# Local attention: inverse norms of q and k by clamp and power on GpSimd instead of logarithm and exponential on ScalarE

### What is the reference?

```python
def l2norm(t):
    return t / jnp.maximum(jnp.linalg.norm(t, axis=-1, keepdims=True), 1e-12)

q, k, v = jnp.split(x @ Wqkv, 3, -1)              # 16 heads of 64
q = l2norm(q) * qs
k = l2norm(k) * ksc
q = q * cos * scale + rotate_half(q) * sin * scale
k = k * cos / scale + rotate_half(k) * sin / scale
out = local_attention(q, k, v)                    # window of 32 and the one before
x = out @ Wo + x
x = ffn_layer(shift_tokens(x), ...) + x
```

### What does the change do?

The square sums get two buffers. GpSimd clamps them to between 1e-24 and 3e38 as soon as they are there, ahead of its addition, and after the addition raises the 8 clamped sums per token to the power -0.5, elementwise against a tile filled with -0.5. ScalarE's Ln and Exp of the 8 sums go away, and so does the clamp of the inverse norms. GpSimd's wait for the transposes of two units before moves ahead of the addition, and VectorE's sum of squares gets a wait for the clamp of two units before.

```diff
-            def log_norms(l, w, tile):
-                act.wait_ge(sq_sum, units(l, w, tile))
-                act.activation(lnss[:], ssr[:], ACT.Ln, bias=tiny[:, 0:1]).then_inc(ln_ready, 1)
-
-            def inverse_norms(l, w, tile):
-                act.wait_ge(ln_ready, units(l, w, tile))
-                if not first(w, tile, 2):
-                    act.wait_ge(rnc_ready, units(l, w, tile) - 2)
-                act.activation(rn[:, tile % 2, :], lnss[:], ACT.Exp, scale=-0.5).then_inc(rn_ready, 1)
...
-                if live0:
-                    log_norms(l, w0, tile0)
-                    inverse_norms(l, w0, tile0)
...
-            pool.memset(tiny[:], NORM_TINY)
+            pool.memset(mhalf[:], -0.5)
...
             def rotate(l, w, tile):
                 slot = tile % 2
+                pool.wait_ge(sq_sum, units(l, w, tile))
+                if not first(w, tile, 2):
+                    pool.wait_ge(rt_tr, units(l, w, tile) - 2)
+                pool.sem_inc(passed)
+                pool.tensor_scalar(ssc[:, slot], ssr[:, slot], NORM_MAX, NORM_MIN * NORM_MIN, ALU.min, ALU.max).then_inc(ssc_ready, 1)
                 pool.wait_ge(cos_done, units(l, w, tile))
                 pool.wait_ge(sin_done, units(l, w, tile))
                 pool.tensor_tensor(qka[:, slot], qkc[:, slot], qks[:, slot], ALU.add).then_inc(add_done, 1)
-                pool.wait_ge(rn_ready, units(l, w, tile))
-                if not first(w, tile, 2):
-                    pool.wait_ge(rt_tr, units(l, w, tile) - 2)
-                pool.sem_inc(passed)
-                pool.tensor_scalar(rnc[:, slot], rn[:, slot, :], 1.0 / NORM_MIN, 0.0, ALU.min, ALU.max).then_inc(rnc_ready, 1)
+                pool.wait_ge(ssc_ready, units(l, w, tile))
+                pool.tensor_tensor(rnc[:, slot], ssc[:, slot], mhalf[:], ALU.pow).then_inc(rnc_ready, 1)
...
             def square_sums(l, w, tile):
                 v.wait_ge(sq_out, units(l, w, tile))
-                v.tensor_reduce(ssr[:], qksq[:].rearrange("p a h d -> p (a h) d"), AX.X, ALU.add).then_inc(sq_sum, 1)
+                if not first(w, tile, 2):
+                    v.wait_ge(ssc_ready, units(l, w, tile) - 2)
+                v.tensor_reduce(ssr[:, tile % 2], qksq[:].rearrange("p a h d -> p (a h) d"), AX.X, ALU.add).then_inc(sq_sum, 1)
```

More of the change, by code:

```diff
@@ L37 @@
 NORM_MIN = 1e-12
-NORM_TINY = 1e-36
+NORM_MAX = 3.0e38
 PADX = WIN + 1
@@ L569, in local_layers @@
         qksq = sb("qksq", [P, 2, GH, QD])
-        ssr = sb("ssr", [P, 2 * GH])
-        lnss = sb("lnss", [P, 2 * GH])
-        rn = sb("rn", [P, 2, 2 * GH])
+        ssr = sb("ssr", [P, 2, 2 * GH])
+        ssc = sb("ssc", [P, 2, 2 * GH])
         rnc = sb("rnc", [P, 2, 2 * GH])
+        mhalf = sb("b_mhalf", [P, 2 * GH])
         rc = sb("rc", [P, NT, 2, QD])
@@ L582, in local_layers @@
         vv = sb("vv", [P, NT, NW, VW])
-        tiny = sb("tiny", [P, 1])
         smx = sb("smx", [P, 2, HP])
@@ L618, in local_layers @@
         sq_sum = sem("sq_sum")
-        ln_ready = sem("ln_ready")
-        rn_ready = sem("rn_ready")
+        ssc_ready = sem("ssc_ready")
         rnc_ready = sem("rnc_ready")
```

### Where does the old version spend its time?

One profiled execution on the slowest core, in us unless ns is written; L12 is line 12 of the kernel. 1 busy time (PEld: TensorE's weight loads), 2 busy tenths in 40 slices (PEclk: granted clock), 3 DMA queues, 4 the chain that ended last, 5 costly groups with the idle time before them and its releaser, 6 DMA issues. The chain is left out here.

```text
span 3065.4 us, 94257 instructions
## 1 busy us (share of the span) xinstructions
PE 2542.9 (83%) x34392; PEld 1565.6 (51%) x34392; DVE 2044.6 (67%) x4548; ACT 1543.9 (50%) x3884; POOL 1041.3 (34%) x1263
## 2 busy tenths in 40 slices
PE   6677658888888888888888888888888886897897
PEld 3233225665466645665466645666366643453543
DVE  3655557777677757777677757776677754564655
ACT  3323226665466645665466645665466653353443
POOL 1111015554255515554355525554255520000000
PEclk9888879999999989999999999999999988999999
DMA  1000012222122212222122222222122210000000
GB/s 54 0 0 0 0 43 55 51 56 72 36 55 52 56 54 57 53 52 70 39 56 53 52 61 52 54 54 57 54 52 56 52 37 25 1 3 3 0 3 3
DMA packets 207901, 121.43 MB, mean 40 GB/s; under 512 B 32752, under 2 KB 201328, under 8 KB 206768
## 3 DMA queue, kind: packets, MB, share of 16 engines
q1 hardware_dynamic: 207792, 119.97, 15.6%
HBM read 32.73 MB, written 1.05 MB: 11 GB/s over the span
## 5 line engine op out<-in xcount | busy, mean ns | idle before, releaser
L1096 POOL TENSOR_TENSOR qka<-qkc,qks 128x512 f32<-128x512 f32 x384 | 486.6, 1267 | 894.9 <-DVE qks L1144 892.0
L795 PE MATMUL PS<-wqkv,xst 128*128 (+1 forms) x768 | 437.4, 652 | 75.4 <-issue 50.5
L1156 DVE TENSOR_REDUCE ssr<-qksq 128x8 f32<-128x512 f32 x384 | 263.4, 686 | 334.0 <-ACT qksq L982 333.2
L1104 POOL TENSOR_TENSOR qkr<-qka,rnc 128x512 f32<-128x512 f32 x384 | 400.4, 1043 | 57.0 <-POOL rnc L1101 0.9
L1023 ACT ACTIVATE pex<-smd 128x256 f32<-128x256 f32 x384 | 160.1, 417 | 384.0 <-DVE smd L1164 384.0
L982 ACT ACTIVATE qksq<-PS 128x512 f32<-128x512 f32 x384 | 229.4, 597 | 217.6 <-PE PS L795 205.7
L803 PEld LDWEIGHTS PS<-ident,qkr 128*128 128x128 f32 x1536 | 193.7, 143 | 212.9 <-issue 197.1
L1144 DVE TENSOR_TENSOR qks<-PS,rs 128x256 f32<-128x256 f32 x768 | 286.6, 415 | 0.0
L873 PE MATMUL PS<-vv,pT 64*32 64x65 f32 x9216 | 216.6, 222 | 81.4 <-DVE XA L1152 67.1
L1137 DVE TENSOR_TENSOR qkc<-PS,rc 128x512 f32<-128x512 f32 x384 | 261.5, 681 | 0.0
L803 PE MATMUL PS<-ident,qkr 128*128 128x128 f32 x1536 | 235.1, 276 | 10.2 <-POOL qkr L1104 10.0
(11 more groups left out here) (248 smaller groups left out, 4813.0 us busy)
## 6 DMA issues: line engine op xcount, KB each, us to landing
vv<-vrow SPq DMA_DIRECT2D x768, 65.0 KB, 2.1
vv<-vrow SPq DMA_DIRECT2D x576, 32.5 KB, 1.9
wog<-in_wo SPq DMA_DIRECT2D x96, 128.0 KB, 2.0
wqkv<-in_wqkv SPq DMA_DIRECT2D x6, 1536.0 KB, 6.0
xst<-X SPq DMA_DIRECT2D x192, 32.0 KB, 1.8
fx<-XA SPq DMA_DIRECT2D x48, 128.0 KB, 2.3
vv<-vrow SPq DMA_DIRECT2D x192, 16.2 KB, 1.8
w<-in_w SPq DMA_DIRECT2D x6, 341.0 KB, 3.9
```

What stands on the lines that cost most here:

```text
L795: pe.matmul(PS[:, BQK[tile % 2], :], xst[:, tile, :], wqkv[:, w % NG, 0:2 * GW], start=True, stop=True).then_inc(qk_mm, 1)
L1096: pool.tensor_tensor(qka[:, slot], qkc[:, slot], qks[:, slot], ALU.add).then_inc(add_done, 1)
L1104: pool.tensor_tensor(qkr[:, slot].rearrange("p a h d -> p (a h) d"), qka[:, slot].rearrange("p a h d -> p (a h) d"), rnc[:, slot].unsqueez ...
L1156: v.tensor_reduce(ssr[:], qksq[:].rearrange("p a h d -> p (a h) d"), AX.X, ALU.add).then_inc(sq_sum, 1)
```

### What were the times without the change?

| | |
|---|---|
| time, median of 3 runs (range) | 3059.05 us (3054.24 to 3065.96) |
| profiled execution | 3067.18 us, span 3065.4 us |
| PE busy | 2542.9 us (83%) |
| DVE busy | 2044.6 us (67%) |
| ACT busy | 1543.9 us (50%) |
| POOL busy | 1041.3 us (34%) |
| granted PE clock, mean | 0.95 |

### What did the forecast say?

The prediction took the ring of PE, ScalarE's evictions and VectorE to set the step, with POOL's added power hidden except at layer starts: 3059 + 17 (6 layers x 2.8 us) = 3076 us, range 3048 to 3235.

### Did it help?

The kernel now needs 0.63% more time.

| | before | after |
|---|---|---|
| time, median (range) | 3061.65 us (3054.24 to 3065.96), 6 runs | 3078.89 us (3075.64 to 3086.67), 6 runs |
| ratio, 95% interval | | 1.0063 [1.0047, 1.0080] |
| profiled execution's span | 3065.4 us | 3075.9 us |

A forecast was written before the change was run, and what follows sets the result against it.

The forecast's parts named there:

- The freed ScalarE time is worth nothing.: ScalarE, steady part: removing Ln and Exp only lengthens its 0.69 us wait for VectorE, giving nothing or a few us.
- The power takes about 1.7 us, between a fixed price and one by elements.: POOL's power on 128x8: about 0.8 us if nearly all fixed, about 2.4 if by elements; 1.7 likeliest.
- Each layer's start loses 2.8 us, 17 us in all.: Layer start: exposed power costs 1.5 us for the first unit, as much again for the next; 6 x 2.8 us.
- The steady part of a layer stays.: Steady step: POOL fills 4.4 of 4.67 us with a 1.7 us power, so the step does not lengthen.
- A power of up to 1.95 us fits into the step.: POOL, steady part: its other work is 2.7 us of a 4.67 us step, leaving room for 1.95 us of power.
- The range of 3048 to 3235 us.: Whole kernel: forecast time range around the predicted 3076 us.
- the forecast's own rival of 3040 us: Power nearly all fixed, evictions 0.05 us earlier per step: 19 us gained; chance 0.10 of faster by over 0.5%.
- its sum for a power of 2.4 us, some 3230 us: Steady part: POOL sets a 5.1 us step instead of 4.67, over about 370 steps, adding 160 us.

### Why was the prediction right, and which step of it missed?

The kernel went from 3061.65 to 3078.89 us, ratio 1.0063 [1.0047, 1.0080]; 3076 us had been forecast.

The main cause is the power on GpSimd. It takes 1.650 us for 8 sums per token where a clamp of 0.193 us stood, and at the start of each of the six layers nothing hides it: the first transposes of rotated q and k waited 3.03 us for GpSimd's product instead of 1.66 us. With a multiplication in place of the power (0.207 us) and all else of the change kept, the kernel ran at 1.0005 [0.9996, 1.0014] of the time before; 18 us went with the power. Part of the 18 us goes with TensorE's clock. In the first 20 us of a layer its granted clock, as a share of full speed, was in the mean 0.85 before, 0.79 after and 0.89 with the multiplication.

- *The freed ScalarE time is worth nothing.* Right. With the power replaced by a multiplication and VectorE's waits reordered, only the lighter ScalarE, the clamp's place and 0.2 us on GpSimd were left of the change, and the ratio was 1.0000 [0.9991, 1.0009]. ScalarE's wait for VectorE before the exponential grew from 384 us to 551 us in total by the change instead.
- *The power takes about 1.7 us, between a fixed price and one by elements.* Right in size, and by luck in part: the forecast took a value between two readings of a single row, 0.696 us on 128x2, and the fixed part of 0.12 us in the upper one came from no row. Measured were 0.696, 1.650 and 2.911 us for 2, 8 and 16 columns, about 0.38 us fixed and 0.159 us for each column.
- *Each layer's start loses 2.8 us, 17 us in all.* Mis-sized. It lost 1.87 us, 11 us in all. The first unit's power cost 1.37 us in the fourth layer, near the 1.5 foreseen. The second unit's was thought to cost as much again. But in that layer VectorE's row maxima of the second unit's scores came 4.81 us behind those of the first before and 4.95 us after: that distance is longer than GpSimd's 4.42 us per unit, and only 0.14 us were added. The long distance goes with TensorE's granted clock, which was at its lower level there (1.2 GHz); in six layer starts of kernels without the power it was full between the two row maxima, and they lay 3.78 or 3.79 us apart. In the first layer, where it had been full, the distance grew to 4.82 us. The forecast had no term for the clock. In the three layers with the same granted clock before and after (0.83 in the first 20 us) the start lost 1.43 us, about one power less one clamp; in the other three the clock was lower after, and it lost 2.31 us. So about 9 of the 11 us are the exposed power, and the rest goes with the clock.
- *The steady part of a layer stays.* This step failed. The mean step went from 4.488 to 4.508 us, 7 us over the six layers by the traces. The diff has an added wait on VectorE ahead of its sum of squares, and the forecast gave it no price. In the first step of each pass of the loop the count of that wait was worked out in a register only behind the wait for the squares, and the sum of squares began 0.12 us after its data instead of 0.03 us. With the two waits in the other order the step was 4.487 us again and the kernel at 1.0048 [1.0034, 1.0062]. So the forecast's 17 us held by luck: one term was 6 us too large and another of 7 us was missing.
- *A power of up to 1.95 us fits into the step.* Too generous. It was worked out from one step of 4.67 us and gaps of 0.2 us. But the steps come in fours, of 4.61, 4.66, 4.02 and 4.66 us; the mean is 4.488 us and GpSimd needs 4.42 us per unit with this power, so 0.07 us were left, not 0.3. With the power on 16 columns GpSimd needed 5.69 us, the step became 5.689 us and the kernel 3540 us.
- *The range of 3048 to 3235 us.* Its lower end doesn't reach the forecast's own rival of 3040 us, though it gave a chance of 0.10 to a kernel faster by over 0.5%. And its sum for a power of 2.4 us, some 3230 us, comes to 3219 us, or 3236 us with the layers' starts.

What stays open: how much of the 7 us of the added wait a time measurement sees. Putting the waits in the other order gained 4.6 us with the power and 1.5 us with the multiplication, neither clear of its interval. The 7 us rest on the step in the traces, which is the same to 0.002 us in every layer of a kernel. Open too is what the clock does from run to run: each kernel's layer starts were read in one trace, so the split of the 11 us is a reading and no experiment.

### What carries over to other kernels?

Price a moved operation on the engine that receives it by an operation of the same kind in the trace, and if there is only one size, bound it by a fixed and by a per-column reading; then hold the receiver's work per unit against the mean step, not against one step. Work that a pipeline hides in its steady part comes out where the pipeline fills: here 1.43 us of a 1.46 us longer operation, once for every layer. Look there at TensorE's granted clock as well, since a longer wait at the fill came with a longer stretch at the lower clock in three of six layers here. A wait added ahead of an instruction isn't free even when it is always satisfied by then (0.02 us of the mean step here, in the traces): look for the instruction that works out its count, and put the added wait ahead of the one that really ends last.

### What did the runs show of the hardware?

- A power on GpSimd costs 159 ns per column of 128 partitions (2, 8 and 16 columns: 0.696, 1.650, 2.911 us), while its addition costs (1.271 - 0.726) / 256 us, or 2.1 ns per column, by the additions on 512 columns and the multiplications on 256 of this trace. The power is some 75 times dearer. The Trainium skill, GPSIMD Engine Reference, section 3.1, has 4497 ns for an addition on 2048 fp32 columns; as an estimate from that figure this is 2.2 ns per column, and this case's additions agree.
- A register instruction that stood between the wait for the squares and the sum that reads them held back this VectorE sum by 0.09 us (0.118 us after the squares instead of 0.031 us).
- TensorE's granted clock at a layer's start fell to 1.2 GHz for some us in most layers, and when and for how long differed between layers of one kernel. At a mean of 0.83 over the first 20 us, unit 7 of the kernel before stood at 29.5 to 30.2 us, at 0.91 at 28.8 us. In the fourth layer of the kernel before it fell while TensorE waited the 1.66 us for GpSimd's product.
- GpSimd at 98% of the mean step (4.42 of 4.508 us) did not lengthen it: with the waits reordered the step was 4.487 us, though one step in four is only 4.02 us long. The two-unit buffers seem to even this out; no run changed their depth.
